# An adjacency product in five groups: full PSUM banks of 512 columns and one of 272, instead of twenty of 500

**Trace summary.** The page is one execution under the profiler, slowest core; times in us unless marked ns, Lnnn a source line. Parts: engine busy times, 40 slices in busy tenths (PEclk is TensorE's granted clock), DMA queues, the critical chain, the costliest instruction groups (busy, mean ns, idle before and its releaser), DMA issues.

```text
span 1132.4 us, 13599 instructions
## 1 busy us (share of the span) xinstructions
PE 1113.5 (98%) x4998; PEld 914.9 (81%) x4998; DVE 974.1 (86%) x683; ACT 765.4 (68%) x482; POOL 23.0 (2%) x47
## 2 busy tenths in 40 slices
PE   5999999999999999999999999999999999999998
PEld 4888888888888888878878888888788887887887
DVE  5899988889999878888988889888888898988887
ACT  4766766666666666676666666666666776666664
POOL 0000000001000000000000001000000010000000
PEclk9999999999999999999999999999999999999999
DMA  9999989999999999999999999999999999999994
GB/s 356 396 408 384 368 331 369 366 358 379 414 387 377 360 369 379 369 392 409 388 367 361 365 381 381 399 402 382 355 355 378 386 372 404 401 380 354 350 391 161
DMA packets 63378, 421.44 MB, mean 372 GB/s; under 512 B 7725, under 2 KB 9205, under 8 KB 63329
## 3 DMA queue, kind: packets, MB, share of 16 engines
q1 hardware_dynamic: 59984, 406.38, 92.6%
q0 software_dynamic: 3344, 14.34, 3.6%
HBM read 415.57 MB, written 5.12 MB: 372 GB/s over the span
## 4 chain that ended last, share of the span: by engine, by line
PE 84%; DVE 6%; DMA 5%; issue 3%; ACT 1%; SPq 1%; DVEq 0%; ACTq 0%
PE acc L536 27%; PE acc L529 27%; PE acc L531 26%; DMA a_ring<-in_adj_tiles 4%; DVE lo_ring L346 4%; ACT hi_ring L286 1%; PE acc L500 1%; PE acc L472 1%; DVE y L407 1%; PE acc L493 1%; DMA items<-in_item_t 1%; SPq L199 1%; PE acc L509 0%; SPq L192 0%; DVE stat L366 0%
## 5 line engine op out<-in xcount | busy, mean ns | idle before, releaser
L346 DVE TENSOR_TENSOR lo_ring<-a_ring,hi_ring 128x2000 fp32r<-128x2000 f32 x390 | 868.9, 2240 | 136.2 <-ACT hi_ring L286 135.8
L286 ACT CAST hi_ring<-a_ring 128x2000 fp32r<-128x2000 f32 x390 | 728.8, 1869 | 350.0 <-PE acc L536 324.0
L529 PE MATMUL acc<-hi_ring,h_lo 128*128 128x500 f32 x1560 | 617.9, 396 | 0.0
L536 PE MATMUL acc<-lo_ring,h_hi 128*128 128x500 f32 x1560 | 607.4, 389 | 3.9 <-DVE lo_ring L346 3.9
L531 PE MATMUL acc<-hi_ring,h_hi 128*128 128x500 f32 x1560 | 604.6, 388 | 0.0
L536 PEld LDWEIGHTS acc<-lo_ring,h_hi 128*128 128x128 f32 x1560 | 293.3, 188 | 67.8 <-DVE lo_ring L346 8.3
L529 PEld LDWEIGHTS acc<-hi_ring,h_lo 128*128 128x128 f32 x1560 | 293.5, 188 | 64.4 <-issue 8.5
L531 PEld LDWEIGHTS acc<-hi_ring,h_hi 128*128 128x128 f32 x1560 | 293.4, 188 | 62.0 <-issue 4.6
L472 PE MATMUL acc<-wi,items 128*128 128x128 f32 x156 | 23.9, 294 | 11.7 <-DMA items<-in_item_t 9.9
L472 PEld LDWEIGHTS acc<-wi,items 128*128 128x128 f32 x156 | 23.0, 206 | 13.9 <-issue 7.5
L351 DVE TENSOR_TENSOR h_full<-acc,bi 128x384 f32<-128x384 f32 x26 | 14.3, 552 | 11.5 <-PE acc L472 11.5
(11 more groups left out here) (27 smaller groups left out, 83.2 us busy)
## 6 DMA issues: line engine op xcount, KB each, us to landing
a_ring<-in_adj_tiles SPq DMA_DIRECT2D x390, 1000.0 KB, 7.0
rows<-in_x_rows POOLq DMA_DIRECT2D x20, 250.0 KB, 7.2
y<-in_x_t POOLq DMA_DIRECT2D x5, 1000.0 KB, 10.4
items<-in_item_t SPq DMA_DIRECT2D x12, 384.0 KB, 8.1
out_t<-y POOLq DMA_DIRECT2D x16, 250.0 KB, 5.5
out_t<-y SPq DMA_DIRECT2D x4, 250.0 KB, 2.1
a_rem<-in_adj_rem SPq DMA_DIRECT2D x20, 31.2 KB, 9.3
items<-in_item_t SPq DMA_DIRECT2D x2, 192.0 KB, 5.8
```

The lines of the kernel that those rows point to most:

```text
L286: nc.scalar.copy(hi_ring[:, r, :], a_ring[:, s, 0:GROUP_W]).then_inc(hi_written, 1)
L346: nc.vector.tensor_tensor(lo_ring[:, r, :], a_ring[:, s, 0:GROUP_W], hi_ring[:, r, :], ALU.subtract).then_inc(lo_written[s], 1)
L529: nc.tensor.matmul(acc[k][:, 0:BANK_W], h_lo[:, c, :], hi_ring[:, r, cols], start=(c == 0), stop=False, skip_group_check=True)
L536: last = nc.tensor.matmul(acc[k][:, 0:BANK_W], h_hi[:, c, :], lo_ring[:, r, cols], start=False, stop=(c == CHUNKS - 1), skip_group_check=True)
```

**Old kernel.**

| | before |
|---|---|
| median of 3 runs | 1132.15 us (1131.33 to 1133.08) |
| profiled execution: its time, its span | 1133.93 us, 1132.4 us |
| TensorE products, busy | 1113.5 us (98% of the span) |
| VectorE busy | 974.1 us (86%) |
| ScalarE busy | 765.4 us (68%) |
| DMA, mean | 372 GB/s, 421.44 MB |
| one weight load for a main product | 188 ns |
| TensorE's waits between 236 and 456 us | 0.2 us, once, for VectorE |
| granted TensorE clock, every stretch of the windows view | 1.00 |

**Computes.**

```python
    def _L0_gnn_ref(user_feat, item_feat, adj, W_item, b_item, W_user, b_user):
        h = item_feat @ W_item.T + b_item
        b = user_feat @ W_user.T + b_user
        return jax.nn.relu(adj @ h + b)
    h = jnp.maximum(_layernorm(x, axis=-1), 0.0)
    x = x + _L0_gnn_ref(h, L0_gnn_item_feat, adj, L0_gnn_W_item, L0_gnn_b_item, L0_gnn_W_user, L0_gnn_b_user)
    return x
```

**Patch.** The number of groups and banks stays; a bank now has 512 columns, and the last bank of the last group has 272, so that groups 0 to 3 have 2,048 columns and group 4 has 1,808. Ring slots and banks have a fixed pitch of 512 columns per bank, the order of the tiles in SBUF changes, and every loop is unrolled. Residual rows are loaded bank by bank between the tiles. The first three tiles are rounded, subtracted and waited for in four parts, and the first tile is also loaded in four. The second trio of h_item is made behind the first tile instead of ahead of it; the weights and bias of the items are loaded from ScalarE's queue; and TensorE runs 8 and then 6 small products on the identity around the first trio. The emptying of a finished group is spread over two tiles of the next.

```diff
-GROUPS = 5
 ACC_BANKS = 4
-GROUP_W = N_USER // GROUPS
-BANK_W = GROUP_W // ACC_BANKS
-PITCH = -(-GROUP_W // 64) * 64
+BANK_PITCH = 512
+SLOT_W = ACC_BANKS * BANK_PITCH
+BANK_W = 512
+GROUP_W = ACC_BANKS * BANK_W
+GROUPS = -(-N_USER // GROUP_W)
+LAST_BANK_W = N_USER - (GROUPS * ACC_BANKS - 1) * BANK_W
 ROW_TILES = 4
 ROW_T = BANK_W // ROW_TILES
+LAST_ROW_T = LAST_BANK_W // ROW_TILES
+RING_GAP = 96
...
+SPLIT_TILES = 3
+PARTS = ACC_BANKS - 1
+WARM_FIRST = 8
+WARM_THEN = 6
...
+def bank_w(g, k):
+    return LAST_BANK_W if g == GROUPS - 1 and k == ACC_BANKS - 1 else BANK_W
+
+
+def row_t(g, k):
+    return bank_w(g, k) // ROW_TILES
+
+
+def group_w(g):
+    return sum(bank_w(g, k) for k in range(ACC_BANKS))
...
-        a_ring = sb("a_ring", [P, A_SLOTS, PITCH])
-        hi_ring = sb("hi_ring", [P, S_SLOTS, GROUP_W], F32R)
-        lo_ring = sb("lo_ring", [P, S_SLOTS, GROUP_W], F32R)
-        h_hi = sb("h_hi", [P, CHUNKS, HID], F32R)
-        h_lo = sb("h_lo", [P, CHUNKS, HID], F32R)
-
-        a_rem = sb("a_rem", [P, BANK_W])
-        h_rem = sb("h_rem", [P, HID])
         wi = sb("wi", [P, HID])
         wu = sb("wu", [P, HID])
         bi = sb("bi", [P, HID])
+        sb("gap", [P, RING_GAP])
+
+        hi_ring = sb("hi_ring", [P, S_SLOTS, SLOT_W], F32R)
+        lo_ring = sb("lo_ring", [P, S_SLOTS, SLOT_W], F32R)
+        h_hi = sb("h_hi", [P, CHUNKS, HID], F32R)
+        h_lo = sb("h_lo", [P, CHUNKS, HID], F32R)
+        a_ring = sb("a_ring", [P, A_SLOTS, SLOT_W])
...
-            sp.dma_start(wi[:, :], w_item_t).then_inc(w_item_loaded, 16)
+            def store(k):
+                sp.wait_ge(y_ready[k], GROUPS)
+                sp.dma_start(out_t[GROUPS - 1, :, k, 0:bank_w(GROUPS - 1, k)], y[:, k, 0:bank_w(GROUPS - 1, k)]).then_inc(last_stored, 16)
+
             sp.dma_start(items[:, 0, 0:TRIO_W], item_t[:, 0:TRIO_W]).then_inc(item_first_loaded, 16)
-            sp.dma_start(bi[:, :], b_item_rows).then_inc(bias_loaded, 16)
-            load_tile(FREE, 0, 0)
+            for k in range(ACC_BANKS):
+                cols = slice(k * BANK_W, (k + 1) * BANK_W)
+                landed = part_loaded[k] if k < PARTS else a_loaded[0]
+                sp.dma_start(a_ring[:, 0, cols], adj_tiles[0, :, cols]).then_inc(landed, 16)
             sp.dma_start(items[:, 0, TRIO_W:PIECE_W], item_t[:, TRIO_W:PIECE_W]).then_inc(item_loaded[0], 16)
-            load_tile(FREE, 1, 1)
+            load_tile(0, 1)
+            load_tile(0, 2)
             load_piece(1)
-            for s in range(2, A_SLOTS):
-                load_tile(FREE, s, s)
+            for c in range(3, A_SLOTS):
+                load_tile(0, c)
...
+            def load_x(g, k):
+                pool.dma_start(y[:, k, 0:bank_w(g, k)], x_t[g, :, k, 0:bank_w(g, k)]).then_inc(x_loaded, 16)
+
+            pool.wait_ge(hi_written, 2)
+            load_rows(0, 0)
+            for g in range(GROUPS):
+                if g > 0:
+                    for k in range(ACC_BANKS):
+                        pool.wait_ge(y_ready[k], g)
+                        pool.dma_start(out_t[g - 1, :, k, :], y[:, k, :]).then_inc(stored, 16)
+
+                    pool.wait_ge(stored, g * (16 * ACC_BANKS))
+                for k in range(UNITS):
+                    if (g, k) != (GROUPS - 1, UNITS - 1):
+
+                        pool.wait_ge(centred_ready, g * UNITS + k + 1)
+                        load_rows(*divmod(g * UNITS + k + 1, UNITS))
+
+                    pool.wait_ge(hi_written, g * CHUNKS + X_AT + k * BODY)
+                    load_x(g, k)
...
+            def round_part(c, k):
+                s, r = c % A_SLOTS, c % S_SLOTS
+                if c == 0 and k < PARTS:
+                    act.wait_ge(part_loaded[k], 16)
+                else:
+                    tile_there(0, c)
+                cols = slice(k * BANK_W, (k + 1) * BANK_W)
+                nc.scalar.copy(hi_ring[:, r, cols], a_ring[:, s, cols]).then_inc(part_hi if k < PARTS else hi_written, 1)
...
+                    if g == 0 and c < SPLIT_TILES:
+                        for part in range(ACC_BANKS):
+                            round_part(c, part)
+                            if c == 0 and part == 0:
+                                h_round_hi(0)
+                    else:
+                        round_hi(g, c)
+                    if g == 0 and c in (1, 4):
+                        h_round_hi(1 if c == 1 else 2)
...
+            def subtract_part(c, k):
+                s, r = c % A_SLOTS, c % S_SLOTS
+                if k < PARTS:
+                    dve.wait_ge(part_hi, c * PARTS + k + 1)
+                else:
+                    dve.wait_ge(hi_written, c + 1)
+                cols = slice(k * BANK_W, (k + 1) * BANK_W)
+                nc.vector.tensor_tensor(lo_ring[:, r, cols], a_ring[:, s, cols], hi_ring[:, r, cols],
+                                        ALU.subtract).then_inc(part_lo if k < PARTS else lo_written[s], 1)
...
+            dve.wait_ge(bias_loaded, 16)
+            h_add_bias(0)
+            for g in range(GROUPS):
+                for c in range(CHUNKS):
+                    if g == 0 and c < SPLIT_TILES:
+                        for part in range(ACC_BANKS):
+                            subtract_part(c, part)
+                            if c == 0 and part == 0:
+                                h_subtract_lo(0)
                     else:
+                        subtract_lo(g, c)
+                    if g == 0:
+                        if c == 0:
+                            h_add_bias(1)
+                        if c == 1:
+                            h_subtract_lo(1)
+                        if c == 3:
+                            h_add_bias(2)
+                        if c == 4:
+                            h_subtract_lo(2)
+                            h_add_bias(3)
+                        if c % TRIO == 0 and c >= 2 * TRIO and c // TRIO + 1 < TRIOS:
+                            h_subtract_lo(c // TRIO + 1)
+                        if c % TRIO == 1 and c >= 2 * TRIO and c // TRIO + LEAD < TRIOS:
+                            h_add_bias(c // TRIO + LEAD)
+                        if c == H_REM_AT + 1:
+                            h_rem_add_bias()
+                    elif c == AHEAD - 1:
+                        empty(g - 1, 0)
+                        empty(g - 1, 1)
+                    elif c == AHEAD:
+                        empty(g - 1, 2)
+                        empty(g - 1, 3)
...
+            def warm(times):
+                for _ in range(times):
+                    nc.tensor.matmul(warm_bank[0:ROW_T, 0:ROW_T], ident[:, :], ident[:, :], start=True, stop=True, skip_group_check=True)
...
+            def tile(g, c):
+                s, r, acc = c % A_SLOTS, c % S_SLOTS, acc_of(g)
+                split = g == 0 and c < SPLIT_TILES
+                for k in range(ACC_BANKS):
+                    if split and k < PARTS:
+                        pe.wait_ge(part_hi, c * PARTS + k + 1)
+                    elif split or k == 0:
+                        pe.wait_ge(hi_written, g * CHUNKS + c + 1)
+                    if c == 0 and g > 1:
+
+                        pe.wait_ge(y_ready[k], g - 1)
+                    cols = slice(k * BANK_W, k * BANK_W + bank_w(g, k))
+                    hi, lo = hi_ring[:, r, cols], lo_ring[:, r, cols]
+                    nc.tensor.matmul(acc[k][:, 0:bank_w(g, k)], h_lo[:, c, :], hi, start=(c == 0), stop=False, skip_group_check=True)
+                    nc.tensor.matmul(acc[k][:, 0:bank_w(g, k)], h_hi[:, c, :], hi, start=False, stop=False, skip_group_check=True)
+                    if split and k < PARTS:
+                        pe.wait_ge(part_lo, c * PARTS + k + 1)
+                    elif split or k == 0:
+
+                        pe.wait_ge(lo_written[s], g * LOADS + c // A_SLOTS + 1)
+                    last = nc.tensor.matmul(acc[k][:, 0:bank_w(g, k)], h_hi[:, c, :], lo, start=False, stop=(c == CHUNKS - 1),
+                                            skip_group_check=True)
+                    if k == PARTS:
+                        last.then_inc(chunk_used[r], 1)
+                    elif c == CHUNKS - 1:
+                        last.then_inc(acc_done, 1)
+
+            pe.wait_ge(ident_set, 1)
+            warm(WARM_FIRST)
+            pe.wait_ge(w_item_loaded, 16)
+            h_trio(0)
+            warm(WARM_THEN)
+            for g in range(GROUPS):
+                if g > 0:
+
+                    pe.wait_ge(normed_t_ready, g * UNITS)
+                if g == 1:
+
+                    pe.wait_ge(h_summed, TRIOS)
+                    pe.wait_ge(h_rem_summed, 1)
```

More of the change, by code:

```diff
@@ L88, with unit_at @@
 AHEAD = 2
-VECTOR_LOOP_AT = 2
-SCALAR_LOOP_AT = 6
+def unit_at(c, at):
+    k, rest = divmod(c - at, BODY)
+    return k if rest == 0 and 0 <= k < UNITS else None
+def bank_w(g, k):
[4 more added lines that the diff above has]
+    return sum(bank_w(g, k) for k in range(ACC_BANKS))
```

(163 more changed lines are left out.)

222 lines of the change are left out of this document (73 added, 149 removed).

**Outcome.** The edit saved 1.6% of the run time.

| | before | after |
|---|---|---|
| median | 1132.62 us (4 runs, 1131.33 to 1133.58) | 1114.20 us (4 runs, 1113.80 to 1114.70) |
| profiled execution, span | 1132.4 us | 1112.0 us |

The ratio is 0.9838, 95% interval 0.9821 to 0.9855: faster by 1.6%, or 18.4 us.

A forecast was written before the change was run, and what follows sets the result against it. The prediction took TensorE to bound the kernel and summed 1132.2 - 7 (start) + 0.8 (given back) - 0.5 (end) = 1125.5 us, with 1117 to 1130 as the range.

The forecast's parts named there:

- TensorE bounds the kernel: Whole kernel: products start every 0.225 us in group 0's steady stretch, and TensorE waits 0.2 us in a whole later group.
- The steady work costs the same, since the number of products and of columns stays: Main products: 4,680 products and 10,000 columns per pass stay, so a fixed part plus a part per column costs the same.
- may be read with less overhead: Main products: 512-column banks at fixed pitch may beat 500 columns' 0.225 us against 0.208 us, saving more than the start.
- The short bank costs 0.12 us a product and hides its weight load: Last bank, 272 columns: 0.12 us a product; small products start 0.11 us apart, so a weight load should hide.
- The start brings 7 us and gives back 0.8: First product on a tile near 9 us instead of 16.27, about 7 us earlier; later just-in-time tiles give back 0.5 to 1.
- The end gets 0.5 us shorter: Kernel's end: the last emptying covers 272 columns instead of 500, about 0.3 us less, and its store is shorter.
- Other moves put nothing on the path: Unrolled loops and residual rows by bank move nothing on the path; subtraction and rounding stay under TensorE's time.

The follow-up runs named there:

- after, 384 bytes lower: The changed kernel without its spacer of 96 words, so both rings, the split items and the load ring start 384 bytes lower: 1114.97 us, ratio 0.9839.

**Why the prediction was wrong.**

The measured time is 1114.2 us; the forecast was 1125.5 us, 1117 to 1130. The direction was right and the size was not. And the direction rested on the smaller part of the gain: the forecast took its whole gain from the start and the end of the kernel, and with banks of 500 put into the changed kernel only 2.5 us of the earlier start were left when group 1 began.

**The main cause of the gain is that TensorE's main products became cheaper beyond their columns.** The distance from one product to the next is its columns at 2.4 GHz plus an extra. With banks of 500 the extra was 17.65 ns (groups 1 to 3). With banks of 512 that start 512 columns apart it is 13.64 ns, and the product costs 226.97 ns instead of 225.98 although it has 12 columns more. The bank of 272 columns costs 126.24 ns, an extra of 12.9 ns. Summed over all 4,680 products by the mean of each group (228.17 ns in group 0, 226.97 in groups 1 to 3, 230.82 and 126.24 in group 4, against 226.0 before) this makes about 1042.5 us instead of 1057.6 us: 15 us of the 20.4 us by which the span fell. The other 5 us are 7.8 at the start, less 4.4 that group 0 gives back in waits and in item products moved into it, 2.2 in waits and interruptions of the later groups, less 0.4 at the end.

Point by point, as the prediction had it:

- *TensorE bounds the kernel.* Right. After the change it is busy for 99% of the span and waits for VectorE 3.7 us in all.
- *The steady work costs the same, since the number of products and of columns stays.* This is the step that failed. It took the 17 ns above the columns for a constant of each product. With banks of 500 put into the changed kernel, and nothing else edited, the time was 1124.5 us, so the cut into 512 and 272 is worth 10.3 us by itself there. The extra is no constant: it depends on where the banks start and how wide they are, together. These are its means over groups 1 to 3:

| kernel | starts of the banks in a slot (columns) | slot pitch | width | mean distance, ns | extra, ns |
|---|---|---|---|---|---|
| before | 0, 500, 1000, 1500 | 2000 | 500 | 225.98 | 17.65 |
| before, four widths | 0, 500, 1000, 1500 | 2000 | 482 to 504 | 218.47 to 227.37 | 17.4 to 18.3 |
| before, recut | 0, 512, 1008, 1504 | 2000 | 512 / 496 | 231.53 / 224.60 | 18.2 / 17.9 |
| before, wide products | 0, 500, 1000, 1488 | 2000 | 512 | 231.62 | 18.3 |
| after, banks of 500 | 0, 500, 1000, 1500 | 2048 | 500 | 225.34 | 17.0 |
| after, 500 of each 512 | 0, 512, 1024, 1536 | 2048 | 500 | 224.94 | 16.6 |
| after, 384 bytes lower | 0, 512, 1024, 1536 | 2048 | 512 | 227.09 | 13.8 |
| after | 0, 512, 1024, 1536 | 2048 | 512 | 226.97 | 13.64 |

  Width 512 at the old starts gives 18.3 ns, the new starts at width 500 give 16.6 ns, and only both together give 13.64 ns. The means hide that at 500 columns on the new starts the stream runs for whole stretches at 15.0 ns or at 18.3 ns of extra and changes between them only where it is interrupted, while at 512 its undisturbed tiles stay at 13.3 ns. The prediction named this side ("may be read with less overhead") as open and put no price on it in its sum. By the Trainium skill, "TensorE: Matmul & The Clock Gate", section on the back-to-back issue gap, the gap between warm matmuls of N columns, each taken by itself, is N/2.4 + 2.5 ns, an estimate of 210.8 ns at 500 columns and 215.8 ns at 512. The stream here, in which each product has its own weight load, doesn't keep to that: its distances are 15 and 11 ns longer and differ by 1.0 instead of 5.0 ns, so the measurement decides.

- *The short bank costs 0.12 us a product and hides its weight load.* Right: 126 ns. But in group 4, which has the short bank, the 512-column products cost 230.82 ns on average instead of 226.97, an extra of 17.5 ns, on the same starts as in groups 1 to 3. For 702 products that is 2.7 us given back. The short bank doesn't do this alone. It is in the first 13 tiles of group 4 as well, and the undisturbed ones among them take 2.42 us for their twelve products, 13.3 ns of extra each. Only behind the small products that interrupt the next two tiles do tiles take 2.47 us (17.2 ns), and a later interruption brings 2.42 back for two tiles. TensorE's timeline after the change, from tile to tile early and late in group 4:

```profile
909.90 0.39 PE L571 MATMUL acc<-hi_ring,h_lo 128*128 128x512 f32 x1
...
912.32 0.39 PE L571 MATMUL acc<-hi_ring,h_lo 128*128 128x512 f32 x1
...
1085.90 0.40 PE L571 MATMUL acc<-hi_ring,h_lo 128*128 128x512 f32 x1
...
1088.37 0.40 PE L571 MATMUL acc<-hi_ring,h_lo 128*128 128x512 f32 x1
```

- *The start brings 7 us and gives back 0.8.* The 7 us were about right, the giving back was mis-sized. The first product starts at 8.44 us instead of 16.27. But in the changed kernel with banks of 500, where it starts at 8.29 us, group 1 begins only 2.5 us earlier than before: 5.5 of 8.0 us are given back. There TensorE stands still for 5.5 us in group 0, against 1.3 us in group 0 before, and two trios of the item products (0.66 us each) now run behind the first product instead of ahead of it: three ran ahead before, and one does now. In the changed kernel itself TensorE stands still for 3.9 us in group 0. The old start gained as little by being early: the kernel before, recut into banks of 512 and 496, has the start's code of before, and in its trace the first product came at 14.99 us, 1.3 us earlier than in the trace of before, and group 1 at 253.02, 0.4 us later. Both kernels with the new start run into the arrival of the tiles. This is ScalarE's timeline after the change:

```profile
12.14 2.18 ACT L324 CAST hi_ring<-a_ring 128x512 fp32r<-128x512 f32 x4 [2.52 <-DMA a_ring<-in_adj_tiles]
...
17.99 1.90 ACT L315 CAST hi_ring<-a_ring 128x2048 fp32r<-128x2048 f32 x1 [1.16 <-DMA a_ring<-in_adj_tiles]
21.15 1.90 ACT L315 CAST hi_ring<-a_ring 128x2048 fp32r<-128x2048 f32 x1 [1.26 <-DMA a_ring<-in_adj_tiles]
...
23.57 1.92 ACT L315 CAST hi_ring<-a_ring 128x2048 fp32r<-128x2048 f32 x1
27.19 1.91 ACT L315 CAST hi_ring<-a_ring 128x2048 fp32r<-128x2048 f32 x1 [1.70 <-DMA a_ring<-in_adj_tiles]
```

  Four of these five times ScalarE had stood still until the tile landed. The DMA engines move 421 to 427 GB/s from 10 to 30 us at a busy share of 1.01 to 1.02, and TensorE is busy for 7.18 of the 10 us from 20 to 30:

```profile
10.00:15.00 5.00, 4.35 (x21) 3.26 (x20) 3.11 (x6) 2.85 (x6) 0.36 (x1) 1.00 1.02 427
...
20.00:30.00 10.00, 7.18 (x32) 5.40 (x32) 9.54 (x10) 6.91 (x6) 0.54 (x1) 1.00 1.02 421
```

  (Windows view: stretch, its length, busy us of TensorE, weight loads, VectorE, ScalarE and GpSimd with their instructions, granted clock, DMA share, GB/s.)

  One wait has another source. These are TensorE's two longest waits after its first product, and what VectorE did ahead of the second:

```profile
22.27 0.50 PE L578 MATMUL acc<-lo_ring,h_hi 128*128 128x512 f32 x1 [1.53 <-DVE lo_ring L379]
...
30.09 0.51 PE L578 MATMUL acc<-lo_ring,h_hi 128*128 128x512 f32 x1 [1.34 <-DVE lo_ring L379]
```

```profile
25.76 0.55 DVE L394 TENSOR_TENSOR h_full<-acc,bi 128x384 f32<-128x384 f32 x1
...
27.75 4.48 DVE L379 TENSOR_TENSOR lo_ring<-a_ring,hi_ring 128x2048 fp32r<-128x2048 f32 x2
```

  The tile for which TensorE waits at 30.09 was rounded by 25.49 (23.57 + 1.92), but VectorE first did its share of h_item and of layer norm and began the subtraction at 27.75. So 1.3 of the 3.9 us are the order of VectorE's work and no late tile. A faster supply alone would not have saved the whole start.

- *The end gets 0.5 us shorter.* It did not: from the last product's start to the end it is 4.0 us, after 3.7 before. The emptying of the short bank is shorter, 0.43 instead of 0.68 us, but the three short products before it are over sooner than three of 500 columns, so VectorE still works on the bank ahead when the last one is done. It finishes 1.06 us after the last product's start, after 1.11 before. And the last stores took longer to land, even that of the short bank. These are the issues of the last stores, first before, then after (name, queue, count, KB each, median us to landing):

```profile
out_t<-y SPq DMA_DIRECT2D x4, 250.0 KB, 2.1
...
out_t<-y SPq DMA_DIRECT2D x1, 136.0 KB, 2.5
```

  Why they did stays open.

- *Other moves put nothing on the path.* Nearly right, with a gain that was not foreseen. TensorE's waits for VectorE after 60 us fell from 2.7 to 0.8 us. Of the 2.7 us, 1.8 lie in three waits 37 us into groups 2 to 4. In group 2 this is right behind the load of a whole group's residual rows in one (1,000 KB, from 486.5 to 497.0 us), and ScalarE stands still for late tiles there, 4.8 us between 470 and 520 us by the waits view of before. In the changed kernel, which loads these rows bank by bank, ScalarE waits for no tile in that stretch. So the smaller residual loads are the likeliest source of this gain; no run tests them alone, nor the emptying that is spread over two tiles. The first row is a wait of ScalarE before (470 to 520 us), the second TensorE's waits after 60 us in the changed kernel:

```profile
ACT hi_ring L286 <- DMA a_ring<-in_adj_tiles: 4.8, 5, 1.8
...
PE acc L578 <- DVE lo_ring L379: 0.8, 4, 0.3
```

**What to carry to other kernels.**

When a kernel is bound by a stream of matmuls that repeat thousands of times, read the distance between their starts and take off the columns at the granted clock: what is left is a cost of its own, and it can depend on the layout of the moving operand. Here equal, full banks that lie back to back at a pitch of 512 columns saved 4 ns in 226, which was most of a 1.6% gain, and in a group with one uneven bank most tiles lost it again behind an interruption by other products. Compare undisturbed tiles one by one, since a mean can mix two kinds of stretches. An earlier first product is worth only as much as the supply behind it: with the DMA engines already full and VectorE busy for 9.5 of 10 us, 8 us at the start ended as 2.5 us in the kernel with banks of 500.

**What the runs showed that was not expected.**

- The distances between starts form a pattern that repeats to about 1 ns. With a slot pitch of 2,000 columns the twelve distances of a tile differ with the slot of the ring (in group 2 their sums are 2,718, 2,723 and 2,692 ns for the three slots, with single distances from 219 to 232 ns). With a pitch of 2,048 they are the same in every slot. In group 2 before, VectorE's subtraction begins anywhere from 2.1 to 4.1 us ahead of the tile's first product, and the sum of a slot stays within 1 ns, so its timing is not the source of that pattern.
- The low extra is also a matter of what came before, told here by tiles that nothing interrupts. After the small products of the item trios or the transposes, a tile of the changed kernel on the same addresses takes about 2,730 to 2,770 ns (with its longer first distance counted as 227 ns) and the next one is back at 2,720 ns. In group 4, where a short bank ends every tile, there is no way back until the next interruption: of 57 undisturbed tiles 13 take 2,420 ns and 44 about 2,467. With 500 columns of each bank the same holds in groups 1 to 3, at 2,680 and 2,720 ns. So one layout has two rates, and an interruption sets which of them the stream keeps.
- What in the chip makes the extra depend on placement, width and the last interruption together stays open. None of the runs separates the read of the moving operand from the read of the weights, and a last group padded to four full banks, or a pitch other than 500, 496 and 512 columns, was not tried.
